# A windowed-attention block: the maximum passes issued one unit ahead, and two elementwise steps moved from VectorE to GpSimd

## The chip, the cores and the metric

One core of a Trainium2 chip runs the whole program. It has five engines with an instruction queue each, served in order: TensorE (PE: matmuls and transposes, into PSUM), VectorE (DVE), ScalarE (ACT), GpSimd (POOL) and SyncE (SP, which issues DMAs). Engines wait for each other by semaphores only. The metric is the device time of the program in microseconds; less is better.

## The reference, cut to what matters

The input x has 8 batches of 512 tokens with 256 features. Three steps are computed: a mixture-of-experts feed-forward step, windowed attention, and the feed-forward step again.

```python
x = x + 0.5 * ffn(layernorm(x))
x = x + attn(layernorm(x))
x = x + 0.5 * ffn(layernorm(x))

def attn(h):                                  # 16 heads of 16, windows of 128 tokens, stride 64: 7 windows
    q, k, v = heads(h @ Wq + bq), heads(h @ Wk + bk), heads(h @ Wv + bv)
    scores = einsum(qw, kw) * scale + pos_bias        # per window, 128 x 128 for each head
    probs = softmax(scores)
    merged[window] += probs @ vw                      # windows overlap, each token divided by its count
    merged[last 128] += the last window once more
    return merged @ Wo + bo
```

The feed-forward step sends each token to one of four groups of two experts, so tokens are sorted by group in DRAM; the table of places has to be made from the normalised rows that the attention stage gives.

## The kernel before, in words

The program has three stages: the first feed-forward step (to about 500 us), the attention stage (about 520 to 1217 us) and the second feed-forward step. Only the attention stage and the helpers it calls are touched.

The attention stage goes through the 8 batches one after the other. A batch has 7 windows, and a window 4 groups of 4 heads, so a batch has 28 units (`UNITS`); unit u is window u // 4, group u % 4. Every engine runs through the same units in its own written order (`batch` of each engine's block); there is no other scheduler. For one unit:

- TensorE multiplies queries and keys (`scores`). It does so for two units at once, at each even unit u for units u + 2 and u + 3, since the two share rows of the array. The scores go to PSUM banks 0 to 3, one for each unit.
- VectorE adds the negative position bias and takes the row minimum of the negated scores, which is the maximum of the scores, with four instructions (`biased`, the line called L1381 in the trace).
- ScalarE computes exponentials with the row sums (L718, four instructions with a read of the accumulator each).
- TensorE transposes the four blocks (`turn`, L758) into the bank that held the unit's scores; VectorE copies them to SBUF (`copy_pt`, L1390), which frees the bank for the scores of a later unit; TensorE multiplies by the values (`values`, L962).

VectorE's order in unit u is `biased` of unit u + 2, then `copy_pt` of unit u, then what else belongs to the unit. TensorE's order in unit u is the scores of units u + 2 and u + 3 (u even; they wait for the copy of unit u - 1), the transposes of u, the values of u - 1, then what else belongs to it.

Once for each window, VectorE inverts the 16 row sums (`inverse`, after the copy of the next window's first unit) and spreads each over the 16 columns of its head, times one over the count of windows (L1399). TensorE turns that into factors (`factors`, L973, at units 2, 6, 10, ... before the unit's other work); VectorE weighs the window's sum by them (`weigh`, L1407, at units 3, 7, 11, ...), and GpSimd adds the result to the context (`accumulate`, L571).

Beside the units, a batch carries work for its neighbours, put at units by the table `SIDE` (`SIDE_LAST` in the last batch). For the next batch: statistics of the layer norm (`stats0`, `stats1`, after units 0 and 1, on VectorE), the power -0.5 on GpSimd, normalisation on VectorE in two halves (`norm0`, `norm1`, two instructions each, L1106), transposes, and the projections for keys, queries and values (`k0` to `v3`, on TensorE; L895 and L909). For the batch before: the output projection, the residual, the same statistics and normalisation for the second feed-forward step (`r_stats0` to `r_norm1`), the logits, and the choice of experts (`choose0` to `choose3`, and `place` at unit 25, which writes the rows' places). GpSimd then scatters the rows to DRAM with four indirect DMAs (`scatter`, L504). Its order in a batch is: power, clearing the context, the last window of the batch before, bias and residual, then windows 0 to 5, with the second power after window 1 and the scatter after window 4 (after window 3 in the last batch). The scatter waits for the places.

Of the kernel before, what the change touches and what calls it, by code (L numbers as in the profile page):

```python
# [11 lines left out]
P = 128  # L12
# [54 lines left out]
def macaron_kernel(nc, x_in, Wq, bq, Wk, bk, Wv, bv, Wo, bo, pos_bias, macro_w, micro_w, gate_w, up_w, down_w, out):  # L67
    ctx = ExitStack()
    with ctx:
# [3 lines left out]
        def sem(name):  # L73
            return ctx.enter_context(nc.semaphore(name))
# [179 lines left out]
        batch_open, unit_open, scatter_open = sem("batch_open"), sem("unit_open"), sem("scatter_open")  # L254

# [3 lines left out]
        def prep_use(b):  # L259
            return b * 2 + (B - 2) if type(b) is not int or b > 1 else B + b  # L260
# [4 lines left out]
        def flat(v):  # L265
# [8 lines left out]
                3: ("norm0",),  # L274
                4: ("norm1",),
# [8 lines left out]
                13: ("k1", "r_norm0", "copy_k1"),  # L284
                14: ("r_norm1",),
# [13 lines left out]
                     11: ("r_stats1",), 13: ("r_norm0",), 14: ("r_norm1",), 15: ("turn_route",), 16: ("copy_route",),  # L299
                     18: ("logits",), 19: ("choose0",), 20: ("choose1",), 21: ("rank", "choose2"),  # L300
                     22: ("choose3", "place")}
        PREP = ("stats0", "stats1", "norm0", "norm1", "turn_prep", "copy_prep", "k0", "k1", "copy_k0",
# [7 lines left out]
        def ahead(b, u, last):  # L310

            if u + 2 < UNITS:
                return b, u + 2
            return None if last else (b + 1, u + 2 - UNITS)
# [158 lines left out]
        def _(pool):  # L473
# [18 lines left out]
            def power(k, src, dst):  # L492

                pool.wait_ge(var_ready, k + 1)
                pool.tensor_tensor(dst, src, mhalf[:], ALU.pow).then_inc(rstd_ready, 1)
# [76 lines left out]

            def bias_residual(b):

                pool.wait_ge(res_loaded, (b + 1) * 16)
                pool.tensor_tensor(stage[:, :, 0:D], stage[:, :, 0:D],
                                   bo_s.unsqueeze(1).to_broadcast([P, TB, D]), ALU.add).then_inc(res_biased, 1)

            def batch(b, par, first_, last):
                if not last:  # L580
                    power(prep_use(b + 1), ln_t[:, 5, :], ln_t[:, 4, :])
                if not first_:

                    pool.wait_ge(o_done, (b - 1) * TB + OPEN)

                    pool.sem_inc(batch_open, 1)
                pool.memset(ctxt[par][:], 0.0).then_inc(ctx_zero, 1)
                if not first_:
                    accumulate(b - 1, 1 - par, NWIN - 1)
                    bias_residual(b - 1)  # L590
                for n in range(NWIN - 1):
                    accumulate(b, par, n)
                    if n == 1 and not first_:
                        power(route_use(b - 1), ln_t[:, 5, :], stage[:, :, C_RSTD])
                    if n == (3 if last else 4) and not first_:
                        scatter(b + (B - 1), route_use(b - 1), stage, B, scattered[1])
                if not first_:
                    pool.wait_ge(scattered[1], b * (16 * TB))
                    pool.sem_inc(stage_free, 1)

            two_by_two(pool, batch)
            bias_residual(B - 1)
# [455 lines left out]
        def _(dve):  # L1058
# [14 lines left out]
            def bc(v, axis, shape):  # L1073
                return v.unsqueeze(axis).to_broadcast(shape)
# [26 lines left out]
            def normalise(k, src, mean, rstd, half=None):  # L1101
                dve.wait_ge(rstd_ready, k + 1)

                dve.wait_ge(xnt_psum, k * DC + OPEN)
                for t in range(TB) if half is None else range(half * TB // 2, (half + 1) * TB // 2):
                    nc.vector.tensor_scalar(xa[:, t, :], src[:, t, 0:D], mean[:, t:t + 1], rstd[:, t:t + 1],  # L1106
                                            ALU.subtract, ALU.mult).then_inc(xa_ready, 1)
# [6 lines left out]
            def norm_route(k, st, half=None):  # L1114
                normalise(k, st, st[:, :, C_MEAN], st[:, :, C_RSTD], half)
# [276 lines left out]
            def inverse(b, par, n, early=False):  # L1392

                dve.wait_ge(p_ready, b * UNITS + (n + 1) * NQ)
                nc.vector.reciprocal(rinv, rsum[:, (par + n) % 2]).then_inc(rinv_ready, 1)
                dve.wait_ge(rinv_ready, b * NWIN + (n + 1))
                if not early:
                    dve.wait_ge(rb_done, b * NWIN + n)
                nc.vector.tensor_scalar(rexp[:], bc(rinv, 2, [P, H, HD]), inv_count[:, n:n + 1], None,  # L1399
                                        ALU.mult).then_inc(rexp_ready, 1)  # L1400
# [15 lines left out]
            def batch(b, par, first_, last):  # L1416
                step = None
                for u in range(UNITS):
                    if ahead(b, u, last):
                        b2, u2 = ahead(b, u, last)  # L1420
                        biased(b2, u2, first_ and 2 <= u2 < NB)
# [12 lines left out]
                    for s in steps(u, first_, last):  # L1434
# [12 lines left out]
                        if s in ("norm0", "norm1"):  # L1447
                            normalise(prep_use(b + 1), xb, mean_b[:], ln_t[:, 4, :], int(s[-1]))
                        if s in ("r_norm0", "r_norm1"):
                            norm_route(route_use(b - 1), stage, int(s[-1]))  # L1450
# [14 lines left out]
            biased(0, 1, True)  # L1465
# [36 lines left out]
```

## Time and profile before

| | |
|---|---|
| median of 3 runs | 1607.8 us (1603.87 to 1611.69) |
| the profiled execution | 1599.55 us |
| its span, first to last instruction | 1596.6 us |
| granted TensorE clock, mean over the span | 0.907 of full speed |
| busy over the span: TensorE, VectorE, ScalarE, GpSimd | 82%, 57%, 41%, 15% |
| the attention stage, 520 to 1217 us: the same | 594.0, 486.3, 420.0, 107.4 us busy of 697.0 |

The time is that of one execution by the device's clock; the span leaves out what lies before the first and after the last instruction. Busy shares are an average over stages with different limits. Matmuls overlap one another, so the busy time of TensorE is not work at its peak. TensorE's clock has two levels, 1.2 and 2.4 GHz; a granted clock of 1.00 means the upper one throughout a stretch and 0.50 the lower.

### The profile page before, as it was taken

The numbers are of one execution on the slowest core, as the hardware profiler recorded it, in microseconds if no ns is written. First come the engines' busy times: TensorE is split into PE (matmuls) and PEld (weight loads), VectorE is DVE, ScalarE is ACT, GpSimd is POOL, SyncE is SP. The second block draws the span as 40 slices with busy tenths as digits, with TensorE's granted clock in tenths as the row PEclk, the third lists the DMA queues.
The fourth block names the chain that finished last, engine by engine and source line by source line (L and its number), as shares of the span: only waits on it lengthen the run. The fifth ranks groups of instructions, "written<-read, shape, count | busy, mean of one in ns | idle before, by whom it ended". The sixth has DMA issues, their size and how long they took to land.

```text
span 1596.6 us, 33067 instructions
## 1 busy us (share of the span) xinstructions
PE 1311.8 (82%) x8771; PEld 856.0 (54%) x8772; DVE 914.8 (57%) x3765; ACT 652.7 (41%) x2339; POOL 244.8 (15%) x286
## 2 busy tenths in 40 slices
PE   4411899999995788889788979888886499999996
PEld 4411466666663455555555555555554266666664
DVE  5789444444442668676677766577764344444442
ACT  1115222222222576657475755557652122222221
POOL 4223001101002002020202011020202110010010
PEclk9999999999997798889788887779966699999998
DMA  9501531000002101020201010020105212000000
GB/s 306 188 27 40 192 123 47 16 13 13 16 13 78 52 2 47 1 61 2 62 2 48 14 49 15 1 61 2 48 1 215 77 57 63 13 16 14 13 16 13
DMA packets 51246, 81.35 MB, mean 51 GB/s; under 512 B 6912, under 2 KB 34816, under 8 KB 51136
## 3 DMA queue, kind: packets, MB, share of 16 engines
q1 hardware_dynamic: 44320, 61.29, 12.0%
q0 software_dynamic: 6816, 18.81, 3.3%
q8 instruction: 44, 0.72, 0.2%
q14 instruction: 66, 0.54, 0.1%
HBM read 45.81 MB, written 27.97 MB: 46 GB/s over the span
## 4 chain that ended last, share of the span: by engine, by line
PE 61%; DVE 17%; issue 7%; ACT 3%; POOL 2%; DMA 1%; DVEq 1%; SPq 0%; another core or an unknown queue 0%; ACTq 0%; POOLq 0%
PE bank L806 24%; PE bank L758 9%; PE bank L938 8%; PE bank L824 8%; DVE w_all L1381 5%; DVE w_all L1390 5%; PE bank L895 4%; PE bank L962 2%; DVE hb L1220 2%; ACT sl L637 2%; PE bank L922 2%; PE bank L973 2%; PE bank L772 1%; PE bank L909 1%; POOL sorted_rows L504 1%
## 5 line engine op out<-in xcount | busy, mean ns | idle before, releaser
L718 ACT ACTIVATE w_all<-w_all 128x128 f32<-128x128 f32 x896 | 347.9, 390 | 245.5 <-DVE w_all L1381 243.3
L806 PE MATMUL bank<-w_all,xt 128*128 x1680 | 389.8, 382 | 11.9 <-DVE xt L1232 3.6
L1381 DVE CUSTOM_DVE_ANT_0 w_all<-bank,w_all 128x128 f32<-128x128 f32 x896 | 206.7, 286 | 150.3 <-PE bank L938 141.1
L806 PEld LDWEIGHTS bank<-w_all,xt 128*128 128x128 f16 x1680 | 165.0, 98 | 195.9 <-issue 36.0
L1220 DVE SCALAR_TENSOR_TENSOR hb<-bank,ew,sl 128x512 f32<-128x512 f32 x140 | 105.0, 750 | 206.5 <-ACT sl L637 206.5
L824 PE MATMUL bank<-w_all,ht 128*128 x1680 | 206.2, 273 | 1.2 <-DVE yt L1245 1.2
L637 ACT ACTIVATE sl<-bank,back 128x512 f32<-128x512 f32 x140 | 95.9, 685 | 237.9 <-PE bank L806 228.1
L1390 DVE COPY w_all<-bank 128x512 f32<-128x512 f32 x224 | 153.9, 687 | 39.4 <-PE bank L758 39.1
L824 PEld LDWEIGHTS bank<-w_all,ht 128*128 128x128 f16 x1680 | 164.2, 98 | 19.3 <-issue 1.7
L758 PE MATMUL bank<-ident,w_all 128*128 128x128 f32 x896 | 170.1, 322 | 3.5 <-ACT w_all L718 3.3
L718 ACT ACTIVATION_READ_ACCUMULATOR w_all<-w_all 128x1 f32 x896 | 168.0, 188 | 0.0
L758 PEld LDWEIGHTS bank<-ident,w_all 128*128 128x128 f32 x896 | 120.2, 163 | 66.8 <-issue 45.4
L641 ACT ACTIVATE xt<-bank 128x256 f16<-128x256 f32 x70 | 26.9, 384 | 245.7 <-PE bank L758 245.7
L1232 DVE SCALAR_TENSOR_TENSOR xt<-bank,xt 128x256 f16<-128x256 f32 x70 | 29.7, 425 | 159.8 <-ACT xt L641 159.8
L571 POOL TENSOR_TENSOR ctxt<-ctxt,ct 128x256 f32<-128x256 f32 x56 | 41.2, 735 | 461.3 <-DVE ct L1407 461.2
L938 PE MATMUL bank<-big,qt 32*128 32x256 f32 x448 | 75.1, 459 | 44.5 <-DVE w_all L1390 40.4
L758 PE MATMUL bank<-ident,xa 128*128 128x128 f32 x192 | 38.2, 365 | 83.7 <-DVE xa L1106 83.7
L938 PE MATMUL bank<-big,w_all 32*128 32x256 f32 x448 | 70.4, 441 | 40.0 <-DVE w_all L1390 39.4
L1238 DVE TENSOR_TENSOR ht<-bank,ht 128x512 f16<-128x512 f32 x140 | 95.2, 680 | 0.6 <-ACT ht L646 0.6
L758 PE MATMUL bank<-ident,hb 128*128 128x128 f32 x560 | 84.1, 273 | 0.0
L646 ACT CAST ht<-bank 128x512 f16<-128x512 f32 x140 | 81.5, 582 | 2.1 <-PE bank L758 2.1
L938 PEld LDWEIGHTS bank<-big,qt 32*128 32x128 f32 x448 | 44.5, 212 | 70.3 <-DVE w_all L1390 44.5
(168 smaller groups left out, 1598.9 us busy)
## 6 DMA issues: line engine op xcount, KB each, us to landing
big<-sorted_rows SPq DMA_DIRECT2D x70, 130.5 KB
saved<-w_all SPq DMA_DIRECT2D x16, 512.0 KB
w_all<-saved SPq DMA_DIRECT2D x4, 2048.0 KB, 14.4
w_all<-mid SPq DMA_DIRECT2D x9, 512.0 KB, 3.5
big<-in_L_attn_hidden_states SPq DMA_DIRECT2D x8, 512.0 KB, 4.1
w_all<-in_L_ffn_gate_w SPq DMA_DIRECT2D x8, 512.0 KB
w_all<-in_L_ffn_up_w SPq DMA_DIRECT2D x8, 512.0 KB
w_all<-in_L_ffn_down_w SPq DMA_DIRECT2D x8, 512.0 KB
```

The source lines that it names most:

```text
L637: nc.scalar.activation(sl[:, e], bank[2 * e][:], ACT.Silu, scale=back[:, 0:1]).then_inc(silu_done, 1)
L646: nc.scalar.copy(ht[:, e, 0], bank[4 + e][:]).then_inc(ht_high, 1)
L718: a = nc.scalar.activation(prob[:, u % NB, h], sbias[:, u % NB, h], ACT.Exp, bias=nmax[:, u % NB, h:h + 1], scale=-1.0, accum_out=rsum[:, ...
L758: return nc.tensor.transpose(dst, src, ident[:])
L806: mm = nc.tensor.matmul(bank[2 * e + w][:], xt[:, hx, c, :], flat(gu16[:, bass.ds(g * E + e, 1), w, hw, c, :]), start=(i == 0), stop=(i == ...
L824: mm = nc.tensor.matmul(bank[6][:, 0:D], ht[:, e, hh, f * P:(f + 1) * P], flat(d16[:, bass.ds(g * E + e, 1), hw, f, :]), start=(e == 0 and ...
L895: mm = nc.tensor.matmul(bank[6 + m][:], w[:, c, m * P:(m + 1) * P], xnt[:, c, :], start=(c == 0), stop=(c == DC - 1))
L938: mm = nc.tensor.matmul(bank[q][:, c * 2 * W:(c + 1) * 2 * W].rearrange("p (e k) -> p e k", e=2), qt[par][rows, c, win], km[par][rows, c, ...
L1220: nc.vector.scalar_tensor_tensor(out=hb[:, e], in0=bank[2 * e + 1][:], scalar=ew[:, e:e + 1], in1=sl[:, e], op0=ALU.mult, op1=ALU.mult).th ...
L1238: nc.vector.tensor_tensor(ht[:, e, 1], bank[4 + e][:], ht[:, e, 0], ALU.subtract).then_inc(ht_ready, 1)
L1381: i = nc.vector.tensor_tensor_reduce(out=sbias[:, u % NB, h], in0=bank[u % NQ][:, h * W:(h + 1) * W], in1=nbias[:, head_at(u % NQ, h)], sc ...
L1390: nc.vector.tensor_copy(pt_s[:, u % 2], bank[u % NQ][:]).then_inc(pt_ready, 1)
```

## The change

Three things change in the attention stage.

1. VectorE issues `biased` one unit ahead instead of two. `ahead` gets the distance as an argument; TensorE's scores keep two.
2. The spread of the inverse row sums moves from VectorE to GpSimd (`spread`). VectorE's `inverse` keeps the reciprocal and now waits, before it overwrites the sums' inverse, for the spread before. GpSimd issues the spread of a window ahead of that window's `accumulate`, that of window 6 at the start of the next batch.
3. The normalisations in the attention stage move to GpSimd (`normalise` there), in one piece right behind each power. Those outside its batches stay on VectorE.

```diff
@@ tables @@
-                3: ("norm0",),
-                4: ("norm1",),
...
-                13: ("k1", "r_norm0", "copy_k1"),
-                14: ("r_norm1",),
+                13: ("k1", "copy_k1"),
...
-        def ahead(b, u, last):
-            if u + 2 < UNITS:
-                return b, u + 2
-            return None if last else (b + 1, u + 2 - UNITS)
+        def ahead(b, u, last, n=2):
+            if u + n < UNITS:
+                return b, u + n
+            return None if last else (b + 1, u + n - UNITS)
@@ gpsimd @@
+            def spread(b, n, early=False):
+                pool.wait_ge(rinv_ready, b * NWIN + (n + 1))
+                if not early:
+                    pool.wait_ge(rb_done, b * NWIN + n)
+                pool.sem_inc(spread_open, 1)
+                pool.tensor_scalar(rexp[:], rinv.unsqueeze(2).to_broadcast([P, H, HD]), inv_count[:, n:n + 1], None,
+                                   ALU.mult).then_inc(rexp_ready, 1)
+
+            def normalise(k, src, mean, rstd):
+                pool.wait_ge(rstd_ready, k + 1)
+                pool.wait_ge(xnt_psum, k * DC + OPEN)
+                pool.sem_inc(norm_open, 1)
+                for t in range(TB):
+                    pool.tensor_scalar(xa[:, t, :], src[:, t, 0:D], mean[:, t:t + 1], rstd[:, t:t + 1],
+                                       ALU.subtract, ALU.mult).then_inc(xa_ready, 1)
...
             def batch(b, par, first_, last):
+                if not first_:
+                    spread(b - 1, NWIN - 1)
                 if not last:
                     power(prep_use(b + 1), ln_t[:, 5, :], ln_t[:, 4, :])
+                    normalise(prep_use(b + 1), xb, mean_b[:], ln_t[:, 4, :])
...
                 for n in range(NWIN - 1):
+                    spread(b, n, first_ and n == 0)
                     accumulate(b, par, n)
                     if n == 1 and not first_:
                         power(route_use(b - 1), ln_t[:, 5, :], stage[:, :, C_RSTD])
+                        normalise(route_use(b - 1), stage, stage[:, :, C_MEAN], stage[:, :, C_RSTD])
                     if n == (3 if last else 4) and not first_:
                         scatter(b + (B - 1), route_use(b - 1), stage, B, scattered[1])
...
             two_by_two(pool, batch)
+            spread(B - 1, NWIN - 1)
             bias_residual(B - 1)
@@ vector @@
             def inverse(b, par, n, early=False):
                 dve.wait_ge(p_ready, b * UNITS + (n + 1) * NQ)
+                if not early:
+                    dve.wait_ge(rexp_ready, b * NWIN + n)
                 nc.vector.reciprocal(rinv, rsum[:, (par + n) % 2]).then_inc(rinv_ready, 1)
-                dve.wait_ge(rinv_ready, b * NWIN + (n + 1))
-                if not early:
-                    dve.wait_ge(rb_done, b * NWIN + n)
-                nc.vector.tensor_scalar(rexp[:], bc(rinv, 2, [P, H, HD]), inv_count[:, n:n + 1], None,
-                                        ALU.mult).then_inc(rexp_ready, 1)
...
-                    if ahead(b, u, last):
-                        b2, u2 = ahead(b, u, last)
-                        biased(b2, u2, first_ and 2 <= u2 < NB)
+                    if ahead(b, u, last, 1):
+                        b2, u2 = ahead(b, u, last, 1)
+                        biased(b2, u2, first_ and 1 <= u2 < NB)
...
-                        if s in ("norm0", "norm1"):
-                            normalise(prep_use(b + 1), xb, mean_b[:], ln_t[:, 4, :], int(s[-1]))
-                        if s in ("r_norm0", "r_norm1"):
-                            norm_route(route_use(b - 1), stage, int(s[-1]))
...
             biased(0, 0, True)
-            biased(0, 1, True)
             two_by_two(dve, batch)
```

## Rows read from the trace of the kernel before

**Rows 1.** Busy time by stretch, three batches: us, busy, TensorE clock, DMA share, GB/s

```profile
600.50:689.30 88.80, 77.65 (x564) 49.85 (x562) 62.32 (x338) 54.09 (x247) 14.19 (x15) 0.85 0.10 28
...
945.90:1046.50 100.60, 87.02 (x559) 55.20 (x559) 62.46 (x338) 54.54 (x250) 15.72 (x17) 0.73 0.10 28
1046.50:1129.70 83.20, 72.25 (x563) 46.48 (x562) 62.39 (x337) 53.20 (x242) 13.70 (x15) 0.90 0.10 28
```

**Rows 2.** Timeline, one pair of batch 0: start, us, engine, line, [idle before <-releaser]

```profile
575.38 1.13 PE L938 MATMUL bank<-big,w_all 32*128 32x256 f32 x8 [1.47 <-DVE w_all L1390]
576.44 0.66 PE L758 MATMUL bank<-ident,w_all 128*128 128x128 f32 x4
576.72 0.29 DVE L1381 CUSTOM_DVE_ANT_0 w_all<-bank,w_all 128x128 f32<-128x128 f32 x1 [1.40 <-PE bank L938]
...
577.39 0.71 PE L973 MATMUL bank<-ident,w_all 128*128 128x128 f32 x4
577.57 0.69 DVE L1390 COPY w_all<-bank 128x512 f32<-128x512 f32 x1
577.69 0.40 ACT L718 ACTIVATE w_all<-w_all 128x128 f32<-128x128 f32 x1 [1.29 <-DVE w_all L1381]
...
578.17 0.28 DVE L1381 CUSTOM_DVE_ANT_0 w_all<-bank,w_all 128x128 f32<-128x128 f32 x1
...
578.82 1.98 PE L895 MATMUL bank<-xnt,w_all 128*128 128x512 f32 x4
579.01 0.69 DVE L1390 COPY w_all<-bank 128x512 f32<-128x512 f32 x1
579.24 0.39 ACT L718 ACTIVATE w_all<-w_all 128x128 f32<-128x128 f32 x1
```

**Rows 3.** Timeline, the first copy of batch 0 behind its transposes

```profile
527.67 1.12 PE L758 MATMUL bank<-ident,w_all 128*128 128x128 f32 x4 [2.84 <-ACT w_all L718]
...
528.82 0.69 DVE L1390 COPY w_all<-bank 128x512 f32<-128x512 f32 x1 [1.20 <-PE bank L758]
```

**Rows 4.** Timeline, units 1 and 2 of batch 2

```profile
694.82 0.74 DVE L1089 BATCH_NORM_STATS2 stats<-w_all 128x6 f32<-128x256 f32 x2
694.96 2.08 PE L938 MATMUL bank<-big,w_all 32*128 32x256 f32 x8 [2.12 <-DVE w_all L1390]
...
696.29 0.16 DVE L1099 TENSOR_TENSOR ln_t<-ln_t 128x4 f32<-128x4 f32 x1
...
696.97 1.11 PE L758 MATMUL bank<-ident,w_all 128*128 128x128 f32 x4
697.26 0.29 DVE L1381 CUSTOM_DVE_ANT_0 w_all<-bank,w_all 128x128 f32<-128x128 f32 x1 [0.80 <-PE bank L938]
```

**Rows 5.** Groups by line, VectorE: busy us, mean ns | idle before

```profile
L1399 DVE TENSOR_SCALAR w_all<-w_all 128x256 f32<-128x256 f32 x56 | 20.5, 367 | 2.2
...
L1106 DVE TENSOR_SCALAR xa<-stage 128x256 f32<-128x256 f32 x32 | 11.6, 406 | 1.2 <-POOL stage L495 1.2
```

**Rows 6.** Groups by line, GpSimd

```profile
L571 POOL TENSOR_TENSOR ctxt<-ctxt,ct 128x256 f32<-128x256 f32 x56 | 41.2, 735 | 461.3 <-DVE ct L1407 461.2
...
L495 POOL TENSOR_TENSOR ln_t<-ln_t,mhalf 128x4 f32<-128x4 f32 x8 | 8.3, 1037 | 70.9 <-DVE ln_t L1099 70.9
...
L563 POOL COPY w_all<-w_all 128x128 f32<-128x128 f32 x4 | 1.2, 296 | 0.1
```

**Rows 7.** Timeline, units 26 and 27 of batch 1: scatters, factors, copy

```profile
682.83 1.06 POOL L504 DMA_INDIRECT sorted_rows<-stage,pos  x1 [7.19 <-DVEq L1160]
...
684.22 1.23 PE L973 MATMUL bank<-ident,w_all 128*128 128x128 f32 x4
...
686.73 0.96 POOL L504 DMA_INDIRECT sorted_rows<-stage,pos  x1 [0.30 <-issue]
688.57 0.69 DVE L1390 COPY w_all<-bank 128x512 f32<-128x512 f32 x1 [3.30 <-PE bank L758]
```

**Rows 8.** Timeline, the last batch: factors of unit 22, fourth scatter

```profile
1197.69 1.22 PE L973 MATMUL bank<-ident,w_all 128*128 128x128 f32 x4
...
1204.16 0.96 POOL L504 DMA_INDIRECT sorted_rows<-stage,pos  x1 [0.30 <-issue]
```

More of the change, by code:

```diff
@@ L254, in macaron_kernel @@
         batch_open, unit_open, scatter_open = sem("batch_open"), sem("unit_open"), sem("scatter_open")
+        spread_open, norm_open = sem("spread_open"), sem("norm_open")
         def prep_use(b):
@@ L298, in macaron_kernel @@
         SIDE_LAST = {5: ("o0",), 6: ("o1", "add0"), 7: ("o2", "add1"), 8: ("o3", "add2"), 9: ("add3",), 10: ("r_stats0",),
-                     11: ("r_stats1",), 13: ("r_norm0",), 14: ("r_norm1",), 15: ("turn_route",), 16: ("copy_route",),
+                     11: ("r_stats1",), 15: ("turn_route",), 16: ("copy_route",),
                      18: ("logits",), 19: ("choose0",), 20: ("choose1",), 21: ("rank", "choose2"),
                      22: ("choose3", "place")}
-        PREP = ("stats0", "stats1", "norm0", "norm1", "turn_prep", "copy_prep", "k0", "k1", "copy_k0",
+        PREP = ("stats0", "stats1", "turn_prep", "copy_prep", "k0", "k1", "copy_k0",
                 "copy_k1", "q0", "q1", "copy_q0", "copy_q1", "v0", "v1", "v2", "v3",
@@ L1099, in norm_stats, with normalise @@
                 nc.vector.tensor_tensor(var, v, dd, ALU.add).then_inc(var_ready, 1)
-            def normalise(k, src, mean, rstd, half=None):
+            def normalise(k, src, mean, rstd):
                 dve.wait_ge(rstd_ready, k + 1)
                 dve.wait_ge(xnt_psum, k * DC + OPEN)
-                for t in range(TB) if half is None else range(half * TB // 2, (half + 1) * TB // 2):
+                for t in range(TB):
                     nc.vector.tensor_scalar(xa[:, t, :], src[:, t, 0:D], mean[:, t:t + 1], rstd[:, t:t + 1],
@@ L1112, in stats_route, with norm_route @@
                 yield from norm_stats(k, st, st[:, :, C_MEAN])
-            def norm_route(k, st, half=None):
-                normalise(k, st, st[:, :, C_MEAN], st[:, :, C_RSTD], half)
+            def norm_route(k, st):
+                normalise(k, st, st[:, :, C_MEAN], st[:, :, C_RSTD])
             def choose(r, rows):
```

## The prediction

> **What bounds the kernel now.** I read the page's span in slices first, to find the attention stage; then the stage batch by batch; then the timeline of a few units; then the waits around the operations that the diff moves. Only the attention stage is touched. Its six middle batches run from 600.5 to 1129.7 us, 88.2 us each, but they differ: 83.2 us at a granted clock of 0.90, 100.6 us at 0.73 [rows 1]. No engine is full there: TensorE is the busiest at about 87%, partly because the same matmuls take longer at the lower clock, and VectorE has some 62 us of work in each batch whatever the batch's length. So the stage is a loop through engines, and its length is a chain.
>
> I write B for a unit's maximum pass (`biased`), X for its exponentials on ScalarE, T for its four transposes (`turn`), C for the copy out of PSUM (`copy_pt`), S for the scores of a pair of units; e is the pair's even unit, o the odd one. One pair with nothing on VectorE besides [rows 2]: S starts at 575.38, B(e+2) follows at 576.72, C(e) at 577.57, B(o+2) at 578.17, C(o) at 579.01, and that copy ends at 579.70 and releases the next S. That is 4.32 us, all VectorE after S. VectorE stood still for the 1.34 us from S to B. What it does besides falls in two classes: after an even unit's copy it lengthens the pair; after an odd unit's copy it runs in that 1.34 us and is free until it exceeds it. T(e) was ready at 576.44, 1.06 after S, and took 0.66: it waits for nothing, since its exponentials are a pair old.
>
> **The new order.** VectorE now goes C(o'), B(o), C(e), B(e+2), C(o), where o' is the odd unit before. After C(o') it has a maximum pass whose scores came a pair ago, so the score wait is covered. What is late next is T(e): from S, 1.06 to T(e), 0.66 for it, and C(e) follows a finished transpose after 0.03 [rows 3]; then 0.60 to B(e+2), 0.84 to C(o), 0.69 for C(o) [rows 2]: 3.88 instead of 4.32. A second chain appears. X(o) can't start before B(o): B(o) starts 0.09 before C(o') ends, X starts 0.97 after its B (576.72 to 577.69) and lasts 1.55 to the start of the next unit's, plus about 0.10 for its tail; T(o) follows, for which I take the 0.03 that C follows T by, 0.66 long, 0.03 to C(o), 0.69: 3.94 from the end of C(o'). Both chains give about 3.9: 0.4 us less for a pair with nothing besides. In this second chain whatever stands after the odd copy is no longer free.
>
> At the lower clock S to B is 2.30 and T starts 2.01 after S and lasts 1.11 [rows 4]. C(e) would start 3.15 after S by the new order and starts 2.30 + 0.86 = 3.16 by the old: nothing gained there.
>
> **Gains, for one middle batch.** (1) VectorE no longer spreads: 7 times 0.37 us, all after even copies, 2.6 us. (2) It no longer normalises. The first halves stood after odd units (3 and 13), in the score wait, and cost nothing; the second halves, after units 4 and 14, cost 2 x 2 x 0.41 [rows 5] = 1.6 us. (3) Not all of it shows: a projection for the next batch holds TensorE 1.98 us [rows 2], and in the pairs of units 12 to 15 and 20 to 21 TensorE would set the pair anyway. I take off 0.37 + 0.8 + 0.37 = 1.5. (4) The order gives 0.4 in some six pairs without a projection, 2.4 us. (5) It takes back where VectorE's statistics stand after an odd copy (units 1 and 11): they last 1.63 us, 694.82 to 696.45 [rows 4], of which 1.34 was hidden; the second chain becomes 3.94 + 1.63 = 5.6 against 4.32 + 0.06 + 0.29 = 4.7 before. At unit 1 that is 0.9 lost at full clock and nothing at the lower, where TensorE has the longer chain; at 11 a projection hides most: together 1.1. Sum: 2.6 + 1.6 - 1.5 + 2.4 - 1.1 = 4.0. Batch 0 has no residual path and the last no preparation, so both lose work and win side-free pairs; I give them the same. Eight batches: 32 us.
>
> **Moved to GpSimd.** No row shows this operation on GpSimd. From below: its copy of 128x128 took 0.296; from above: its two-input add of 128x256 took 0.735 [rows 6]. I take twice the copy, 0.6, since the operation has one tensor input and twice the columns. The Trainium skill, "GPSIMD Engine Reference", section 4.1, says not to use that engine for elementwise work that VectorE can do: about 2x slower with two inputs, roughly line rate with one. The 0.735 and 0.296 fit that; by its 2x a spread would be 0.7 where I put 0.6, one microsecond over the seven stalls below.
>
> Where the copies are hidden: after `r_stats1` GpSimd does its power, 1.04, four normalisations, 2.4, then the spread of window 2, 0.6, in all 4.3 with the latencies; TensorE needs that spread about one pair and S, T(e) and V later (5.6 + 2.1, less some 2.0 of weighing and statistics): a cover of some 1.4 us. The same after `stats1`, with more room.
>
> **The stall.** The spread of window 5 is queued on GpSimd behind `scatter` (window 4's turn), which waits for `place`, done by VectorE at unit 25; TensorE wants that spread at unit 26, in order, ahead of two projections, T(27) and V(26). In batch 1 the scatters start at 682.83 and the fourth ends at 687.69 [rows 7]; with 0.30 to the next instruction and 0.6 for the spread, TensorE could start the factors at 688.6. It started them at 684.22: 4.4 us late. VectorE already waits 3.30 us for TensorE there, so there is no slack to take it in. In the last batch the scatter stands after window 3, so window 4's spread, wanted at 1197.69, comes at 1206.1: 8.4 late [rows 8]. The five between, read alike, are 4.4 to 6.0; the seven sum to 38.8. Behind each, TensorE restarts on the lower clock, where batch 1 stands already (its factors took 1.23, those of [rows 2] 0.71): I add 2 us, and 0.5 for GpSimd's spread at the stage's end. 41 us.
>
> **Sum.** -32 + 41 = +9 to +10 us. The profiled execution took 1599.55 (span 1596.6 and 2.95 around it), so 1609.5, 0.6% more. The median of the runs, 1607.8, is 0.5% above that execution; on it the forecast is **1618 us**.
>
> **Bounds.** With GpSimd's operation at 0.30 the stalls shrink by 2 us; at 0.735 they grow by 1. The order's gain lies between nothing (the second chain is late everywhere) and 0.44 in all 14 pairs: gains of 13 to 55 us in all, the upper end only if TensorE never sets a pair. The stall lies between half of 39, if TensorE catches up within the next pair, and 39 plus 1.5 us of slow restart at each of seven places, 50.
>
> **Rivals.**
> (a) *The clock comes back; faster.* Middle batches average 88.2 us, the one at clock 0.90 took 83.2 [rows 1]. With the score wait covered TensorE idles less in the pairs from unit 2 to 25. If all six ran at that batch's level, 6 x 5 = 30 us come off: 1609.5 - 30 = 1579.5, on the median 1588. It decides from 18 us on, 3 a batch. For it: the slow pairs stand where VectorE had most besides. Against: each stall adds an idle stretch, and idling is where the slow pairs begin: S at 694.96 waited 2.12 us and ran at half speed [rows 4].
> (b) *GpSimd is late elsewhere too; slower.* From about 0.9 us an operation the cover of 1.4 us is gone. At 1.5 us, five operations cost 4.5 more: some 3 us after each statistics, 6 a batch, 35 in all, and 6 more in the stalls: 1650, on the median 1659. The power row [rows 6], 1.04 for four columns, shows that its instructions can be dear; the copy and the add speak against it.
> (c) *Nothing to be seen.* The two sums cancel, within 8 us: 1599.55 to 1607, on the median 1608 to 1615; it needs only a gain of 1 us a batch more than mine.
>
> **Chances.** The measurement can't tell 0.5%, 8 us, from no change. My forecast (slower by 8 to 30 us) 0.38, (c) with small gains or losses 0.28, (a) with a cheaper stall 0.25, (b) 0.09. So faster 0.25, same 0.28, slower 0.47. Range: from (a)'s 1588 less 4 to 1646, between my upper bounds (50 of stall, 15 of gains) and (b).
>
> **What the changed profile would show.** Right: TensorE's factors wait for GpSimd's spread once in each of seven batches, 4 to 9 us, with the scatters ahead of it on GpSimd; B no longer waits for S; pairs without other work of 3.9 us; C waiting for T, and T for X, in most pairs. Wrong: factors that start as before (then the stall is not there and the time is near 1575); GpSimd's new operations above 0.9 us; a granted clock of 0.9 or more in all batches, or below 0.8 in most, either of which outweighs my sum.

## The result, and the profile after

The changed kernel took 1610.5 us, the kernel before 1604.0 us (medians of 20 runs each). The ratio is 1.0067, with a 95% interval of 1.0043 to 1.0091: slower by 0.4 to 0.9%, about 11 us, where the prediction had 0.6%. Ratios here leave disturbed runs out and medians don't, so the one isn't the quotient of the others. By the medians alone it is 6.5 us, 0.4%. The forecast of 1618 us was set on a median of three runs, 1607.8; over twenty runs the kernel before has 1604.0. The profiled execution has a span of 1611.0 us, 14.4 more than before; it is one execution against one, and the twenty of the kernel before lie between 1584.7 and 1624.3 us. The page's first part, after (granted clock 0.899, before 0.907):

```profile
span 1611.0 us, 33103 instructions
...
PE 1316.3 (82%) x8771; PEld 852.6 (53%) x8772; DVE 872.8 (54%) x3653; ACT 652.4 (40%) x2339; POOL 362.8 (23%) x398
```

VectorE's share fell from 57% to 54% and GpSimd's rose from 15% to 23%. So the work moved as meant, and it bought nothing. Busy time by stretch, in the columns of [rows 1], for batches 1, 3, 6 and the last:

```profile
603.20:692.30 89.10, 76.25 (x562) 47.93 (x561) 56.67 (x322) 53.34 (x244) 30.25 (x30) 0.85 0.10 28
...
781.10:870.10 89.00, 73.79 (x562) 46.60 (x561) 56.74 (x322) 53.17 (x242) 30.23 (x30) 0.87 0.10 28
...
1044.20:1129.50 85.30, 72.76 (x562) 46.02 (x561) 56.61 (x322) 53.16 (x242) 30.25 (x30) 0.88 0.10 29
1129.50:1232.00 102.50, 79.96 (x528) 51.20 (x526) 54.20 (x303) 47.23 (x227) 28.58 (x29) 0.63 0.09 24
```

A middle batch has 5.7 us less on VectorE and 16 more on GpSimd, and is hardly shorter: 87.7 us on average against 88.2. The last batch is some 15 us longer, at a clock of 0.63.

Where the waiting went is in the waits of the attention stage (who waits, for whom: us in all, times, the longest). First the kernel before, in which L1381 is B, L1390 is C, L758 is T and L718 is X:

```profile
DVE w_all L1381 <- PE bank L938: 141.1, 91, 8.4
...
DVE w_all L1390 <- PE bank L758: 39.1, 30, 4.4
...
PE bank L758 <- ACT w_all L718: 3.3, 2, 2.8
```

The same view after, where B is L1401, C L1410, T L778, X L738, the spread L576 and the factors L993:

```profile
DVE w_all L1410 <- PE bank L778: 236.3, 143, 7.7
...
PE bank L993 <- POOL w_all L576: 46.5, 8, 8.5
...
PE bank L778 <- ACT w_all L738: 27.2, 27, 3.6
...
DVE w_all L1401 <- PE bank L958: 3.3, 7, 1.4
```

The wait that the new order was to cover is covered (B for S: 141.1 to 3.3 us), and C waits for T instead, 236.3 us where it was 39.1. New on the other side stands TensorE's wait for the spread on GpSimd: eight times, 46.5 us. GpSimd's groups (busy us, mean ns, idle before):

```profile
L576 POOL TENSOR_SCALAR w_all<-w_all 128x256 f32<-128x256 f32 x56 | 51.7, 924 | 99.3 <-DVE w_all L1417 99.0
...
L584 POOL TENSOR_SCALAR xa<-stage 128x256 f32<-128x256 f32 x28 | 33.8, 1218 | 2.1 <-POOL stage L493 2.1
```

A spread takes 0.924 us and a normalisation 1.218, where 0.6 was assumed and 0.735 was the upper bound; on VectorE they were 0.367 and 0.406 [rows 5].

The stall itself, at units 25 to 27 of batch 1, in the timeline:

```profile
676.82 0.24 DVE L1417 RECIPROCAL w_all<-w_all 128x16 f32<-128x16 f32 x1
...
680.79 0.17 DVE L1179 CAST pos<-posf 128x4 int32<-128x4 f32 x1
...
681.25 0.43 PE L982 MATMUL bank<-w_all,va 128*32 128x128 f32 x8
...
681.86 1.11 POOL L502 DMA_INDIRECT sorted_rows<-stage,pos  x1 [6.33 <-DVEq L1180]
...
685.81 0.96 POOL L502 DMA_INDIRECT sorted_rows<-stage,pos  x1 [0.30 <-issue]
...
686.82 0.93 POOL L576 TENSOR_SCALAR w_all<-w_all 128x256 f32<-128x256 f32 x1
...
687.80 1.22 PE L993 MATMUL bank<-ident,w_all 128*128 128x128 f32 x4 [6.13 <-POOL w_all L576]
...
688.82 1.91 PE L929 MATMUL bank<-w_all,xnt 128*128 128x256 f32 x4
...
691.58 0.69 DVE L1410 COPY w_all<-bank 128x512 f32<-128x512 f32 x1 [7.69 <-PE bank L778]
```

It is read from the bottom: VectorE's copy waited 7.69 us for transposes that stand on TensorE behind the factors; the factors waited 6.13 us for the spread; the spread had stood on GpSimd behind four scatters [rows 7]; and GpSimd had idled 6.33 us ahead of the scatters for the places. The spread's input, the inverse of the row sums (first line), was there at 677.06, so for 4.80 of the 6.33 us GpSimd stood idle with that spread ready and could not reach it. Behind the stall the factors took 1.22 us, the lower clock's length.

Pair lengths, taken from the ends of the odd units' copies in both timelines (us; sums over the six middle batches, beside batch 0 and the last, where the last has its stall in the pair of units 22 and 23):

| | before | after |
|---|---|---|
| units 0 to 7 | 155.4 | 156.6 |
| units 8 to 15 | 135.9 | 127.7 |
| units 16 to 21 | 122.2 | 100.8 |
| units 22 to 25 | 71.4 | 65.6 |
| units 26, 27 | 44.3 | 75.6 |
| batch 0 | 71.0 | 73.1 |
| last batch, units 22, 23 | 6.4 | 15.0 |
| last batch, the others | 74.3 | 80.9 |

The stall's pairs are 31.3 + 8.7 = 40 us longer, all the others together 25.5 us shorter. That is the span's 14.4.

### The profile page after: what moved, and what is told of

Same layout as the page of the kernel before. It is cut to its first block, busy times and chain, and to the rows that moved or that the text cites. A ratio compares the mean times of both kernels' runs of the same rounds, so it can differ in the third digit from the quotient of the medians.

```text
span 1611.0 us, 33103 instructions
## 1 busy us (share of the span) xinstructions
PE 1316.3 (82%) x8771; PEld 852.6 (53%) x8772; DVE 872.8 (54%) x3653; ACT 652.4 (40%) x2339; POOL 362.8 (23%) x398
## 4 chain that ended last, share of the span: by engine, by line
PE 62%; DVE 13%; issue 8%; ACT 4%; POOL 3%; DMA 1%; SPq 0%; DVEq 0%; ACTq 0%; POOLq 0%
PE bank L826 23%; PE bank L778 11%; PE bank L958 8%; PE bank L844 7%; PE bank L915 3%; DVE w_all L1410 3%; DVE w_all L1401 3%; PE bank L982 2%; PE bank L993 2%; PE bank L942 2%; DVE hb L1240 2%; POOL sorted_rows L502 2%; ACT sl L657 2%; PE bank L929 1%; ACT w_all L738 1%
## 5 line engine op out<-in xcount | busy, mean ns | idle before, releaser
L738 ACT ACTIVATE w_all<-w_all 128x128 f32<-128x128 f32 x896 | 348.2, 390 | 279.5 <-DVE w_all L1401 274.8
L1410 DVE COPY w_all<-bank 128x512 f32<-128x512 f32 x224 | 154.5, 690 | 237.1 <-PE bank L778 236.3
L1401 DVE CUSTOM_DVE_ANT_0 w_all<-bank,w_all 128x128 f32<-128x128 f32 x896 | 203.3, 282 | 14.4 <-issue 6.0
L778 PE MATMUL bank<-ident,w_all 128*128 128x128 f32 x896 | 172.1, 324 | 27.7 <-ACT w_all L738 27.2
L778 PEld LDWEIGHTS bank<-ident,w_all 128*128 128x128 f32 x896 | 118.2, 163 | 100.8 <-ACT w_all L738 59.5
L738 ACT ACTIVATION_READ_ACCUMULATOR w_all<-w_all 128x1 f32 x896 | 168.0, 188 | 0.0
L778 PE MATMUL bank<-ident,xa 128*128 128x128 f32 x192 | 35.4, 346 | 84.0 <-DVE xa L1126 84.0
L516 POOL DMA_INDIRECT mid<-yt,yidx x35 | 33.4, 955 | 301.8 <-DVE yt L1265 301.8
L516 POOL DMA_INDIRECT out<-yt,yidx x35 | 33.6, 959 | 300.1 <-DVE yt L1265 291.0
L993 PE MATMUL bank<-ident,w_all 128*128 128x128 f32 x224 | 51.5, 366 | 46.5 <-POOL w_all L576 46.5
L958 PE MATMUL bank<-big,w_all 32*128 32x256 f32 x448 | 73.1, 455 | 17.1 <-DVE w_all L1410 16.6
```

The lines of the kernel that those rows point to most:

```text
L516: pool.indirect_dma_start(dst, bass.IndirectOffsetOnAxis(ap=yidx[:, 0:1], axis=0), yt[:], None).then_inc(y_scattered, 16)
L738: a = nc.scalar.activation(prob[:, u % NB, h], sbias[:, u % NB, h], ACT.Exp, bias=nmax[:, u % NB, h:h + 1], scale=-1.0, accum_out=rsum[:, ...
L778: return nc.tensor.transpose(dst, src, ident[:])
L958: mm = nc.tensor.matmul(bank[q][:, c * 2 * W:(c + 1) * 2 * W].rearrange("p (e k) -> p e k", e=2), qt[par][rows, c, win], km[par][rows, c, ...
L993: mm = nc.tensor.matmul(bank[4 + (par + n) % 2][:, (DC + m) * W:(DC + m + 1) * W], rexp[:, m * HC:(m + 1) * HC, :].rearrange("p h i -> p ( ...
L1401: i = nc.vector.tensor_tensor_reduce(out=sbias[:, u % NB, h], in0=bank[u % NQ][:, h * W:(h + 1) * W], in1=nbias[:, head_at(u % NQ, h)], sc ...
```

## The experiments

What the prediction rests on is a gain, from work off VectorE and from the order, and a larger loss where the spread stands behind the scatters. Against it stood that GpSimd's operations cost wherever they are wanted, that the order or the clock makes the difference, or that nothing does. The expectations number the theories that each run sets against one another. Ratios are to the kernel before; 1% is 16 us.

**1. The spread ahead of the scatters.** One move in GpSimd's order, on the changed kernel:

```diff
                 for n in range(NWIN - 1):
-                    spread(b, n, first_ and n == 0)
+                    if first_ or n != (4 if last else 5):
+                        spread(b, n, first_ and n == 0)
                     accumulate(b, par, n)
...
                     if n == (3 if last else 4) and not first_:
+                        spread(b, n + 1)
                         scatter(b + (B - 1), route_use(b - 1), stage, B, scattered[1])
```

> The changed kernel, but GpSimd issues the one spread that stood behind the scatter (window 5, in the last batch window 4) ahead of it. Theory 1 (the stall of TensorE's factors behind the scatter is the cost, some 41 us, against some 32 us of gains): the time falls by about 41 us against the changed kernel, to a ratio of 0.975 to 0.987 against the kernel before, and pairs of units 26 and 27 go from 12.5 to 7 or less. Theory 2 (GpSimd's instructions, 0.92 and 1.21 us instead of my 0.6, and the tighter loop are the cost, the stall is filled by work that TensorE would do late anyway): 0.997 to 1.007.

Measured: 0.9768 (0.9719 to 0.9816), span 1559.1 us. The timeline of batch 1 at the same place:

```profile
673.12 0.94 POOL L576 TENSOR_SCALAR w_all<-w_all 128x256 f32<-128x256 f32 x1 [1.77 <-DVE w_all L1419]
...
677.29 0.66 PE L984 MATMUL bank<-w_all,va 128*32 128x128 f32 x8
...
677.88 1.23 PE L995 MATMUL bank<-ident,w_all 128*128 128x128 f32 x4
677.89 1.11 POOL L502 DMA_INDIRECT sorted_rows<-stage,pos  x1 [3.82 <-DVEq L1182]
```

The spread now runs in what was GpSimd's idle time, and the factors follow the values at once. Over the whole stage the group of the factors waits 1.4 us for GpSimd:

```profile
L995 PE MATMUL bank<-ident,w_all 128*128 128x128 f32 x224 | 48.0, 347 | 1.4 <-POOL w_all L576 1.4
```

So Theory 1 holds: one spread in seven batches, four instructions too late in a queue, costs 1.0067 - 0.9768 = 0.030 (with the two intervals, 0.024 to 0.035), 48 us, and without it the change gains 37. The same operations at the same GpSimd prices stand in this kernel, so the prices themselves are not the loss.

**2 to 4. The three parts alone,** on the kernel before: the order (passes one ahead), the spread on GpSimd in the order of the change, the normalisation on GpSimd.

```diff
# 2
-                    if ahead(b, u, last):
-                        b2, u2 = ahead(b, u, last)
+                    if ahead(b, u, last, 1):
+                        b2, u2 = ahead(b, u, last, 1)
...
# 3, GpSimd; in VectorE's inverse the spread is taken out
             def batch(b, par, first_, last):
+                if not first_:
+                    spread(b - 1, NWIN - 1)
...
                 for n in range(NWIN - 1):
+                    spread(b, n, first_ and n == 0)
                     accumulate(b, par, n)
...
# 4, GpSimd; VectorE's two halves are taken out of the table
                     power(prep_use(b + 1), ln_t[:, 5, :], ln_t[:, 4, :])
+                    normalise(prep_use(b + 1), xb, mean_b[:], ln_t[:, 4, :])
```

> The kernel before with the maximum passes one unit ahead and nothing else. Theory 1 (two chains of about 3.9 us in place of one of 4.32; work after an odd copy no longer hidden, here the first halves of the normalisations too): 10 us of gain less some 6 to 12 for those halves, a ratio of 0.995 to 1.003. Theory 2 (the order is where the gain of the change lies): 0.975 to 0.99. Theory 3 (the order costs, since exponentials and transposes now stand in the chain): 1.005 to 1.02.

Measured: 1.0001 (0.9972 to 1.0029), which is Theory 1's. The order by itself is worth nothing, within 5 us; by that theory this holds some 10 us of gain and as much loss, since the first halves of the normalisations come out of hiding here, so that run 6 is the cleaner trial. The order does what it should: the groups of T and B in this kernel, where T now waits 40.1 us for X and B 3.3 us for S.

```profile
L758 PE MATMUL bank<-ident,w_all 128*128 128x128 f32 x896 | 172.6, 324 | 41.2 <-ACT w_all L718 40.1 <-issue 0.7
```

```profile
L1381 DVE CUSTOM_DVE_ANT_0 w_all<-bank,w_all 128x128 f32<-128x128 f32 x896 | 205.7, 285 | 15.4 <-issue 6.9 <-PE bank L938 3.3 <-DVE rs L1141 2.1
```

> The kernel before with the spreads on GpSimd, in the changed kernel's places, and nothing else: maximum passes two units ahead, normalisation on VectorE. Theory 1: the stall costs 39 to 46 us, the spreads taken off VectorE give back 15: 1.013 to 1.022. Theory 2 (with maximum passes two ahead the other engines run on through the stall and catch up): 0.99 to 1.003.

Measured: 1.0136 (1.0096 to 1.0176), Theory 1's. The stall is there with the old order of passes too, 46.0 us of it:

```profile
L986 PE MATMUL bank<-ident,w_all 128*128 128x128 f32 x224 | 48.5, 349 | 46.0 <-POOL w_all L579 46.0
```

> The kernel before with the normalisations of the attention stage on GpSimd and nothing else. Theory 1 (only the halves after units 4 and 14 cost, and the second partly stood in a pair that TensorE sets): 6 us less, 0.993 to 0.999. Theory 2 (four instructions of 1.2 us hold up what follows on GpSimd): 1.003 to 1.012.

Measured: 0.9988 (0.9941 to 1.0035). The 6 us that the prediction's second term is worth would fit, and so would nothing: inconclusive (by the medians of all runs the ratio is 0.992).

**5 to 7. The parts without the stall.** All have the spread ahead of the scatters. 5 is the spread alone (passes two ahead, normalisation on VectorE), 6 adds the normalisation on GpSimd, 7 is run 1 with the normalisation back on VectorE. Run 6 against run 1, as an example:

```diff
-                    if ahead(b, u, last, 1):
-                        b2, u2 = ahead(b, u, last, 1)
-                        biased(b2, u2, first_ and 1 <= u2 < NB)
+                    if ahead(b, u, last):
+                        b2, u2 = ahead(b, u, last)
+                        biased(b2, u2, first_ and 2 <= u2 < NB)
...
             biased(0, 0, True)
+            biased(0, 1, True)
```

> The kernel before with the spreads on GpSimd and the one of them that stood behind the scatter issued ahead of it; order of the passes and normalisation as before. Theory 1 (the stall is one price, 41 us, wherever it stands; without it the spreads taken off VectorE give back 7 x 0.37 us a batch, some 15 to 20 us): 0.985 to 0.992. Theory 2 (the parts pay only together): 0.995 to 1.003.

Measured: 0.9823 (0.9753 to 0.9892), below Theory 1's range with an interval that reaches into it; Theory 2 is out. The spread off VectorE is worth 28 us (17 to 40; by the medians of all runs 20), where the prediction's terms give it about 15. Against run 3, which differs in the place of that one spread alone, it is 0.031 lower: the stall's price a second time, 50 us (37 to 63; by the medians 39).

> Spread ahead of the scatter, spreads and normalisations on GpSimd, maximum passes two units ahead: against the kernel with the spread ahead of the scatter and all three parts (0.977) it leaves out the order. Theory 1 (order worth 10 us, so this one has 25 of the gains): 0.980 to 0.988. Theory 2 (the order pays only once VectorE's work besides is gone, and most of the gain is its own): 0.990 to 1.000. Theory 3 (the order gives nothing here either): 0.972 to 0.980.

Measured: 0.9733 (0.9674 to 0.9792), not told from run 1. So the order gives nothing here either (Theory 3), with the rest of the change around it: run 1, which has it, is 0.35% longer, with an interval of 0.76 to either side, and the 10 us of the prediction would have made it 0.6% shorter.

> Spread ahead of the scatter, spreads on GpSimd, maximum passes one unit ahead, normalisations back on VectorE in halves after units 3, 4, 13 and 14. Theory 1 (normalising on GpSimd is worth the second halves alone, 6 us, and with passes one ahead also the first halves, another 6 to 12, since they are no longer hidden): 0.983 to 0.990. Theory 2 (GpSimd's four instructions of 1.2 us make its first spread of a batch late, so taking them away gains): 0.968 to 0.976.

Measured: 0.9895 (0.9843 to 0.9948), which is Theory 1's. Against run 1 the normalisation on GpSimd is worth 1.3% (0.5 to 2.0) with passes one ahead; run 6 against run 5 gives 0.9%, with an interval that reaches nothing. Run 7 against run 5 is the order a third time: 0.7% worse, with an interval of 0.9 to either side.

**8 and 9. Where VectorE's other work stands.** If a second chain through X takes the order's gain back wherever something follows an odd copy, then that work has to stand elsewhere. Run 8 is run 1 with what follows an odd unit's copy, and what follows the next even unit's, both moved to before that even copy, behind its maximum pass:

```diff
+                    if u % 2 == 0:
+                        for v in ((u - 1, u) if u else (u,)):
+                            besides(b, par, first_, last, v, got)
                     copy_pt(b, u, first_ and u < 2)
```

> The changed kernel with the spread ahead of the scatter, and VectorE's work besides the units issued ahead of an even unit's copy (that of the odd unit before too), behind the maximum pass. Theory 1 (in the new order VectorE waits there for TensorE's transposes, 1.0 us at full clock and over 2 at the lower, and work put there is hidden up to that, while behind an odd copy it delays pass, exponentials and transposes): 2 to 3 us a batch less than with the spread ahead alone, 0.960 to 0.970. Theory 2 (TensorE or the clock sets these pairs): 0.973 to 0.981.

Measured: 0.9754 (0.9682 to 0.9826), within Theory 2's range and no better than run 1. The pairs aimed at did become shorter (units 12, 13: 6.1 to 5.2 us; 24, 25: 5.3 to 4.7), but others became longer: units 14, 15 from 5.4 to between 6.6 and 7.6 in all six middle batches, units 16, 17 from 4.3 to 7.3 in three.

Run 9 is run 6 (two ahead) with the statistics and the inverse moved behind odd copies, where the old order hides them:

```diff
-        SIDE = {0: ("stats0",),
-                1: ("stats1",),
+        SIDE = {1: ("stats0",),
+                3: ("stats1",),
...
-                    if u % NQ == 0:
+                    if u % NQ == 1:
                         if n >= 0:
```

> The kernel with the spread ahead of the scatter, spreads and normalisations on GpSimd and maximum passes two ahead (0.973), with VectorE's inverses and statistics moved from even to odd units, where the wait for the scores hides up to 1.34 us of them; GpSimd's powers and normalisations follow one window later. Theory 1 (in the old order what stands after an even copy lengthens the pair and what stands after an odd one is free): 7 x 0.24 of inverses and 1.5 of statistics, some 3 us a batch: 0.953 to 0.965. Theory 2 (with the spreads gone TensorE or its clock sets most pairs): 0.968 to 0.980.

Measured: 0.9716 (0.9668 to 0.9764), the lowest ratio of all, span 1557.0 us and clock 0.927. It can't be told from run 6 or run 1.

**10. Half the stall.** The changed kernel with the spread between the second and the third scatter.

```diff
                 for t in range(TB):
+                    if between and t == TB // 2:
+                        between()
                     pool.indirect_dma_start(sorted_rows, bass.IndirectOffsetOnAxis(ap=pos[:, place_no, t:t + 1], axis=0),
```

> The changed kernel with the spread that stands behind the four scatters issued behind the second: the stall is shorter by two of them, 2.5 us, in seven places. Theory 1 (the stall costs its length): 18 us less than the changed kernel, 0.990 to 0.999. Theory 2 (what costs is that there is a stall, through the clock): 1.000 to 1.008. Theory 3 (most of it is hidden once it is half as long): 0.975 to 0.985.

Measured: 0.9821 (0.9777 to 0.9865), in Theory 3's range. In the timeline of batch 1 the stall is cut from 6.13 to 3.60 us:

```profile
684.13 0.96 POOL L504 DMA_INDIRECT sorted_rows<-stage,pos  x1 [0.30 <-issue]
685.14 0.93 POOL L578 TENSOR_SCALAR w_all<-w_all 128x256 f32<-128x256 f32 x1
...
686.13 1.22 PE L997 MATMUL bank<-ident,w_all 128*128 128x128 f32 x4 [3.60 <-POOL w_all L578]
```

Over the stage it falls from 46.5 to 29.0 us, by 17.5; the time falls by 0.0246, 39 us (31 to 48). The rest lies elsewhere. The pairs of units 4 to 7 of batch 2, first after, then in run 10 (columns as in [rows 1]):

```profile
703.81:719.30 15.49, 15.43 (x78) 9.78 (x79) 6.89 (x41) 6.75 (x33) 6.27 (x6) 0.52 0.11 35
```

```profile
703.59:713.25 9.66, 8.82 (x78) 5.97 (x79) 6.89 (x41) 6.41 (x33) 6.24 (x6) 1.00 0.17 57
```

The same 78 matmuls take 15.49 us at a granted clock of 0.52 and 9.66 at 1.00. Over the middle batches the pairs of units 4 to 7 came from 79.8 us to 63.8. That the shorter stall is why they kept the upper clock is argued, not shown: pairs of units 0 and 1 were 6.7 us longer in the same profile, and run 1, with no stall, has 66.8 us in units 4 to 7, more than run 10.

## Why the prediction was right

The sign, the size and the place were right: 0.67% against 0.6%, and a stall that outweighs the gains. The stall was understood; that the difference came out so near is partly luck. The prediction's own bounds, gains of 13 to 55 us and a stall of 20 to 50, left the sign open, and the gains are near their sum, 37 against 32, although their parts are not: the order gave nothing for its 10 us, batch 0 lost where it was given a gain of 4, and some 17 us from TensorE's clock in units 16 to 21, which the sum did not hold, stand in their place. By its own steps:

- **The stall** came out as worked out. Seven stalls and one wait at the stage's end, 46.5 us, where 38.8 + 0.5 had been put; 6.13 us in batch 1 (4.4 expected) and 8.45 in the last (8.4). Two things made the middle ones longer: GpSimd's 0.92 for the assumed 0.6, and TensorE, which in batch 1 had been ready 1.39 us after the first scatter began [rows 7] and was now ready 0.18 us before it (681.68 against 681.86). The pairs grew by 40 us, against 41 in the sum. Runs 1 and 5 put the price at 48 (39 to 56) and 50 us, since without the stall its pairs become shorter than they were: in run 1 they take 37.6 + 7.3 us for 44.3 + 6.4 before, and so 45.7 less than with the stall.
- **Gains (1) and (2)**, work off VectorE, are right in kind; their sizes are known roughly. With (3) taken off, the terms come to some 15 and 6. Run 5 gives 28 (17 to 40) for the first. For the second, with passes two ahead, run 4 gives nothing that can be told, and run 6 against run 5 nothing to 29; the 20 us of run 7 against run 1 hold the first halves too, which passes one ahead would not hide. What the sum lacked is the clock. Units 16 to 21 of batch 1 and of batch 6 before, and of batch 1 after:

```profile
646.42:668.53 22.11, 20.61 (x132) 13.15 (x132) 10.86 (x61) 12.50 (x56) 1.45 (x2) 0.77 0.00 1
...
1093.83:1111.14 17.31, 15.81 (x132) 10.10 (x132) 10.84 (x61) 12.34 (x55) 1.45 (x2) 1.00 0.01 1
```

```profile
651.72:668.52 16.80, 15.95 (x132) 10.12 (x132) 10.05 (x59) 12.83 (x60) 3.30 (x4) 1.00 0.01 2
```

  In batch 1 VectorE has 0.8 us less to do there, and the stretch is 5.3 us shorter. Batch 6 of the kernel before ran it at the upper clock in 17.31, so the change itself is worth 0.5 there and the clock 4.8. In the six middle batches these pairs give 21.4 of the 34.2 us that all pairs but the stall's give, some 18 of them by the clock. What brings it is open, and no one part does so alone: over these pairs it is 0.80 before, 0.80 and 0.81 with the spread alone (runs 3 and 5, 120.4 and 119.2 us there for 122.2), 0.91 and 0.94 with the normalisation and the order alone (runs 4 and 2), and 1.00 in the changed kernel and in runs 6 and 7, which have two parts each. The prediction costed each edit by the time that it takes from a chain; rival (a) named the other effect and was held for an alternative, when it was a part of the gain; the last batch, at a clock of 0.63, gave some of it back. On the whole the clock did not come back, 0.899 against 0.907, so as a case (a) is out.
- **Gains (4) and (5)**, the order, were put at 2.4 - 1.1 a batch, 10 us in all. Runs 2, 6 and 7 each show nothing. The gain in a pair without other work is there. The pair of units 18 and 19 of batch 1, after:

```profile
656.10 1.13 PE L958 MATMUL bank<-big,qt 32*128 32x256 f32 x8 [0.43 <-DVE w_all L1410]
...
657.02 0.40 ACT L738 ACTIVATE w_all<-w_all 128x128 f32<-128x128 f32 x1
...
657.16 0.66 PE L778 MATMUL bank<-ident,w_all 128*128 128x128 f32 x4
...
657.86 0.69 DVE L1410 COPY w_all<-bank 128x512 f32<-128x512 f32 x1 [0.97 <-PE bank L778]
658.47 0.28 DVE L1401 CUSTOM_DVE_ANT_0 w_all<-bank,w_all 128x128 f32<-128x128 f32 x1
658.72 0.66 PE L778 MATMUL bank<-ident,w_all 128*128 128x128 f32 x4
...
659.41 0.69 DVE L1410 COPY w_all<-bank 128x512 f32<-128x512 f32 x1
```

  From the end of the copy before (656.05) to 660.10 it is 4.05 us, where the two chains were put at about 3.9 and the old pair was 4.39 in most batches (and in run 6, which has the old order). X(o) starts at 657.02, T(o) when it is through at 658.72, C(o) at 659.41: the second chain, as drawn. What failed is what stands against it. Runs 6 and 1 differ in the order alone. Of the pairs from unit 8 on, in the middle batches and at the upper clock in both (granted 0.98 or more; medians of two to six batches), seven are shorter in the new order, by 2.3 us a batch together, which is term (4)'s 2.4; three are longer, by 2.4: units 12, 13 (5.21 to 6.11) behind the second statistics, units 26, 27 (5.09 to 6.13) behind the choice and the places, and units 20, 21 (7.96 to 8.42), which hold projections. Term (5) let a projection hide most at unit 11, where 0.9 shows, and did not count the work behind unit 25's copy at all. Units 0 to 7 lose 1.4 us a batch in run 2. And batch 0, which was given the gain of the others, loses: in the five profiles with passes one ahead and VectorE's other work in its old place (after, runs 1, 2, 7 and 10) it takes 73.1 to 77.8 us, 74.8 on average at clocks of 0.73 to 0.78; in five with two ahead (before, runs 3 to 6) 70.4 to 74.5, 71.5 on average at 0.79 to 0.90. The last batch of run 2 is 4.9 us longer than before. Why TensorE runs more of batch 0 at the lower clock in the new order is open.
- **Moved to GpSimd** was mis-sized: 0.924 and 1.218 us, over the upper bound. By the Trainium skill, "GPSIMD Engine Reference", section 4.1, an operation with one tensor input runs there at roughly line rate and one with two about 2x slower than on VectorE. The traces disagree: these two have one tensor input and are 2.5 and 3.0 times as long as on VectorE, and longer than GpSimd's own two-input add of the same shape, 0.735 [rows 6]. (The 0.7 that the prediction took from that page's 2x uses its figure for two inputs on an operation with one.)
- **Rival (b)** thereby passed the 0.9 us from which it was to decide, which was also a sign that the prediction had named for being wrong, and still did not come. Behind the second statistics of batch 2:

```profile
731.09 1.04 POOL L493 TENSOR_TENSOR stage<-ln_t,mhalf 128x4 f32<-128x4 f32 x1 [0.82 <-DVE ln_t L1119]
732.45 4.83 POOL L584 TENSOR_SCALAR xa<-stage 128x256 f32<-128x256 f32 x4 [0.31 <-POOL stage L493]
737.26 0.93 POOL L576 TENSOR_SCALAR w_all<-w_all 128x256 f32<-128x256 f32 x1
```

  The spread is done at 738.19 and TensorE's factors start at 738.67, straight behind other matmuls. The cover had been put at 1.4 us with the five operations at 0.6 each; they took 2.8 longer and 0.48 was left, so it was 3.2. The prediction's step fell short there: TensorE came to its factors some 1.8 us later than it had put. Run 1 shows that the rest of GpSimd's new work is hidden everywhere: 1.4 us of waiting for it in all.

Rival (c), nothing to be seen, needed a gain of 1 us a batch, 8 us in all, beyond the sum's 32. Run 1 gives 37 of gain and 48 of stall: both terms were some 5 to 7 us larger than forecast, and their difference stayed.

## What to carry to other kernels

When work moves to an engine with spare time, read that engine's queue in order: what counts is not its share (23% here) but which waiting instruction stands ahead of the new one. One spread behind four scatters that wait for something else cost 48 us, more than all that the move gained, and setting it ahead of them turned 0.7% slower into 2.3% faster. A wait that is covered comes back as the next one in the loop (141 us at B became 197 more at C), so an order is worth only what the second chain leaves. A change can be worth more than the time that it takes out of a chain where pairs then run at TensorE's upper clock; look for the same stretch at both lengths, here 17.3 and 22.1 us in the kernel before, and count what the clock gives apart from what the change gives.

## What the runs showed of the hardware

- GpSimd's `tensor_scalar` of 128x256 fp32: 0.924 us with one operation on a broadcast input, 1.218 with two operations and two scalars for each partition. VectorE: 0.367 and 0.406 [rows 5].
- The stretch from unit 4 to 7 took 15.49 or 9.66 us with the same instructions, at granted clocks of 0.52 and 1.00. Nearly 6 us of a batch hang on this one, and which of them run at the lower clock differs from kernel to kernel far from the place of an edit.
- A stall cut from 46.5 to 29.0 us returned 39 of the 48 us that its removal returns (intervals above).
